# A DLRM tower kernel: one more feature by one-hot products, and another order of batches in the even tile

## The chip, the cores and the metric

The kernel runs on one core of a Trainium2 chip. The metric is the device time in microseconds (us), the median over runs; lower is better. The engines of a core run their own instruction streams and meet at semaphores: TensorE (PE; PEld is its weight load), VectorE (DVE), ScalarE (ACT), GpSimd (POOL) and SyncE (SP), which here only issues DMAs.

## What is computed

For each of 2048 samples, 26 embedding rows of 128 numbers are looked up; with the dense row they give 27 vectors. All pairwise dot products of the 27 and the dense row go through three layers. Cut to what matters:

```python
e = jnp.stack([tbl_0[ids[:, 0]], ..., tbl_25[ids[:, 25]]], axis=1)
sd = jnp.einsum('bfd,bd->bf', e, dense)
ss = jnp.einsum('bfd,bgd->bfg', e, e)
z = jnp.concatenate([dense, sd, ss[:, iu, ju]], axis=1)
h = jnp.concatenate([z, dense], axis=1)
h = jnp.maximum(h @ W_top1 + b_top1, 0.0)
h = jnp.maximum(h @ W_top2 + b_top2, 0.0)
y = h @ W_top3
```

Tables have 1000 or 1250 rows, 12,500 rows, or (one) 125,000. Feature f of the kernel (1 to 26) reads table f - 1; feature 0 is the dense row.

## The kernel before

The samples are 16 tiles of 128. Tiles go in pairs k = 0 to 7: the even tile (u = 0) and the odd tile (u = 1). Pairs 1 to 6 are a hardware loop, pairs 0 and 7 are written out.

A feature of a tile reaches `feats[u]` (embedding number on the partitions, sample and feature along the row) in one of two ways:

- *Gathered* ("cold") features, 19 of them in five `COLD_GROUPS` of 4, 4, 4, 4 and 3: GpSimd fetches their rows with one indirect DMA per feature and tile (`gather`), TensorE transposes a group with the identity (`transposes`), ScalarE copies the PSUM bank to `feats` (`empty_cold`).
- *One-hot* ("hot") features, 7 of them in four `HOT_PAIRS`: the whole table stays in SBUF in chunks of 125 rows, each split into two rounded parts. VectorE compares the row numbers (`hot_ids`, loaded afresh for each pair of tiles) with the row number of each partition and so makes one one-hot matrix per chunk (`make_onehot`, 8 or 10 chunks). TensorE multiplies both parts of each chunk with it (`onehot_products`), for the even and the odd tile of the pair at once (256 columns): 32 products for a pair of features with 8 chunks, 20 for the lone feature 24 with 10 chunks. ScalarE copies the result to both `feats` (`empty_hot`). A one-hot for two features is 516 wide, for one 264.

Both kinds go through the same two PSUM banks `tp0` and `tp1`, used in turn in the order of `BATCHES`: a batch may start when ScalarE has copied the batch two places ahead of it (`bank_free`, `tp_copied`). The one-hots have two slots, also in turn: the third set may be made when TensorE has done the first products, the fourth when it has done the second.

Per tile TensorE then multiplies `feats` with itself (`gram_half`, four batches of 8 into two banks `gp`); VectorE and ScalarE each copy half of every batch to `dots` (`copy_grams`), each bank before it is used again. SyncE packs `dots` into `z[u]` by 11 small DMAs. Layers 1 to 3 of a tile run in the next pair: layer 1 in four chunks between the batches, after the batches that `LAYER1_AFTER` names; layer 2 after the first Gram batch, layer 3 after the third. In the last tile `LAYER1_AFTER_LAST` holds and layer 2 comes ahead of the last two batches.

Every engine has a fixed order. ScalarE: the last Gram copy of the tile before, the dense column (`place_dense`), the batches in order, the four outputs of layer 1 (`relu1`), the Gram copies. VectorE per pair: one-hot sets 3 and 4, the even tile's next row numbers (`next_rows`, which lets GpSimd gather the even tile of the next pair), the even Gram copies with layer 2's outputs in between (`relu2`), one-hot sets 1 and 2 of the next pair, the odd tile's next row numbers, the odd Gram copies.

Of the kernel before, what the change touches and what calls it, by code (L numbers as in the profile page):

```python
# [9 lines left out]

HOT_PAIRS = ((9, 15), (18, 22), (23, 25), (24,))
COLD_GROUPS = ((1, 2, 3, 4), (5, 6, 7, 8), (10, 11, 12, 13), (14, 19, 20, 21), (16, 17, 26))
K = 125

ROWS = 3
# [27 lines left out]
def build(nc, io):  # L45
# [38 lines left out]

    BATCHES = []
    for i in range(NC):
        if i < NH:
            BATCHES.append(("hot", i))  # L90
        BATCHES.append((0, i))
    BATCHES += [(1, i) for i in range(NC)]
    EACH = len(BATCHES) // 2
    assert len(BATCHES) % 2 == 0

    def bank_and_turn(k, kind, i):
        n = BATCHES.index((kind, i))
        return n % 2, EACH * k + n // 2
# [7 lines left out]
    pieces, zrows = pair_pieces(NF)  # L106
    ZC = len(zrows)
    assert ZC == -(-PAIRS // P)
    LAYER1_AFTER = (0, 1, 2, 4)
    LAYER1_AFTER_LAST = (0, 1, 2, 2)  # L110

    QUEUES = ("sp", "act", "pool")
# [15 lines left out]
    with ctx:  # L128
# [98 lines left out]
        def there(t):  # L227

            return not isinstance(t, int) or 0 <= t < TILES
# [126 lines left out]
        def _(dve):  # L356
# [2 lines left out]
            def stage_rows(u, t):  # L359
                copy(idx[u][:, :], ids[:, bass.ds(t * FIELDS, FIELDS)]).then_inc(idx_staged, 1)  # L360

            def make_onehot(k, i):

                v, turn = slot_and_turn(k, i)

                found = hot_ids[0:K, ids_at[i]:ids_at[i + 1]].rearrange("k (r n) -> k r n", r=ROWS)
                found = found[:, :, :wide[i] // ROWS]
                if isinstance(k, int) and k == 0:
                    if i == 0:
                        dve.wait_ge(first_hot_ids_loaded, 16)  # L370
                    else:
                        dve.wait_ge(hot_ids_loaded, 16)
                elif i == 0:
                    dve.wait_ge(hot_ids_loaded, 16 * (k + 1))
                if not isinstance(turn, int) or turn > 0:

                    b, before = bank_and_turn(k, "hot", i - 2) if i > 1 else bank_and_turn(k - 1, "hot", NH - 2 + i)
                    dve.wait_ge(tp_ready[b], before + 1)
                for c in range(chunks[i]):
                    to = onehot[v][:, c * wide[i]:(c + 1) * wide[i]].rearrange("k (r n) -> k r n", r=ROWS)  # L380
                    made = dve.tensor_scalar(to, found, row_of32[0:K, c:c + 1], None, ALU.is_equal)  # L381
                made.then_inc(onehot_ready[v], 1)

            dve.sem_inc(gram_copied_dve, 2)
            dve.wait_ge(first_ids_loaded, 16)
# [47 lines left out]
            def next_ids_and_tiles(k):  # L433
                next_rows(0, k)
                copy_grams(0, 2 * k)
                if there(2 * k + 2):
                    for i in range(2):
                        make_onehot(k + 1, i)
                next_rows(1, k)
                copy_grams(1, 2 * k + 1)  # L440

            def pair0(k):
                for s in range(2):
# [45 lines left out]
        def _(act):  # L489
# [37 lines left out]
            def split_step(s):  # L527

                act.wait_ge(table_loaded[s], 16 * 2)
                copy(table_of(parts[0], s), staged[s]).then_inc(rounded, 1)  # L530

            def pair(k):
                for u in range(2):
                    t = 2 * k + u
                    if isinstance(t, int) and t == 0:
                        for s in range(6):
                            split_step(s)
                        act.wait_ge(dense_loaded, 16)
                    place_dense(u, t)
                    for i in range(NC):  # L540
                        if u == 0 and i < NH:
                            empty_hot(k, i)
                            if isinstance(k, int) and k == 0 and i == 0:
                                for s in range(6, HOT):
                                    split_step(s)
                        if i == NC - 2 and not there(t + 1):
                            relu1(t - 2)
                        empty_cold(k, u, i)
                    if there(t - 2) and there(t + 1):
                        relu1(t - 2)  # L550
                    copy_grams(u, t)
# [13 lines left out]
        def _(pe):  # L565
# [32 lines left out]
            def gram_wait(u, k, t):  # L598

                pe.wait_ge(dense_placed, t + 1)  # L600

                for i in (NC - 2, NC - 1):
                    b, turn = bank_and_turn(k, u, i)
                    pe.wait_ge(tp_copied[b], turn + 1)

            def gram_half(u, t, h):
# [59 lines left out]
            def pair(k):  # L666
                for u in range(2):
                    t = 2 * k + u
                    behind = there(t - 2)
                    for i in range(NC):  # L670
                        if u == 0 and i < NH:
                            onehot_products(k, i)
                        if i == NC - 2 and not there(t + 1):

                            layer2(t - 2)
                        transposes(k, u, i)
                        if i == 0 and behind:
                            layer1_wait(u, k - 1)
                        for c in range(C1):
                            if behind and (LAYER1_AFTER if there(t + 1) else LAYER1_AFTER_LAST)[c] == i:  # L680
                                last = layer1_chunk(u, t - 2, c, h1p[:, c * P:(c + 1) * P])
                                if c == C1 - 1:
                                    last.then_inc(h1_ready, 1)
                    gram_wait(u, k, t)
                    for h in range(HALVES):
                        gram_half(u, t, h)
                        if behind and there(t + 1):

                            if h == 0:
                                layer2(t - 2)  # L690
                            if h == 2:
                                layer3(t - 2)
# [97 lines left out]
```

## Time and profile before

| | us |
|---|---|
| median of 3 runs | 418.92 (417.96 to 420.29) |
| the profiled execution | 419.3, its span 417.5 |
| TensorE busy in the span | 365.6 (88%) |
| VectorE busy | 266.7 (64%) |
| ScalarE busy | 208.5 (50%) |
| GpSimd busy | 294.9 (71%) |
| 16 DMA engines, mean rate | 90 GB/s |

The span is from the first to the last instruction. Busy shares are means over stages; what sets the time is read from the order and the waits of one pair of tiles, which repeats. A wait that has several semaphores is put down to the one that came last. A gather keeps GpSimd busy and is followed by an issue time that counts as idle.

### The profile page before, as it was taken

The numbers are of one execution on the slowest core, as the hardware profiler recorded it, in microseconds if no ns is written. First come the engines' busy times: TensorE is split into PE (matmuls) and PEld (weight loads), VectorE is DVE, ScalarE is ACT, GpSimd is POOL, SyncE is SP. The second block draws the span as 40 slices with busy tenths as digits, with TensorE's granted clock in tenths as the row PEclk, the third lists the DMA queues.
The fourth block names the chain that finished last, engine by engine and source line by source line (L and its number), as shares of the span: only waits on it lengthen the run. The fifth ranks groups of instructions, "written<-read, shape, count | busy, mean of one in ns | idle before, by whom it ended". The sixth has DMA issues, their size and how long they took to land.

```text
span 417.5 us, 8249 instructions
## 1 busy us (share of the span) xinstructions
PE 365.6 (88%) x3058; PEld 354.6 (85%) x3058; DVE 266.7 (64%) x497; ACT 208.5 (50%) x386; POOL 294.9 (71%) x314
## 2 busy tenths in 40 slices
PE   0658837999999998999999998999999998999797
PEld 0657737999889998999889988999889988989696
DVE  5984546935968289735967289735967289725063
ACT  2254645255743584455643583455643583455540
POOL 5877777777777777777777777777777777777110
PEclk9969968899999999999999999999999999999999
DMA  7996122242223322241223322242223322221100
GB/s 201 278 311 206 52 72 58 68 143 55 70 60 68 138 65 60 68 146 51 69 61 82 122 68 58 68 147 51 69 64 99 103 69 57 70 57 52 39 14 7
DMA packets 21248, 37.51 MB, mean 90 GB/s; under 512 B 7465, under 2 KB 13575, under 8 KB 21234
## 3 DMA queue, kind: packets, MB, share of 16 engines
q0 software_dynamic: 9824, 19.97, 17.9%
q1 hardware_dynamic: 11236, 17.29, 13.6%
q8 instruction: 9, 0.15, 0.2%
q10 hardware_dynamic: 174, 0.07, 0.1%
q14 instruction: 5, 0.04, 0.0%
HBM read 34.21 MB, written 0.01 MB: 82 GB/s over the span
## 4 chain that ended last, share of the span: by engine, by line
PE 58%; DVE 19%; POOL 9%; issue 8%; ACT 3%; DMA 1%; DVEq 0%; POOLq 0%
PE tp L583 24%; PE gp L613 19%; DVE onehot L381 14%; POOL rows L323 9%; PE h1p L625 5%; PE h2p L635 4%; DVE dots L345 3%; PE tp L594 3%; ACT feats L494 3%; PE h1p L623 2%; DMA rows<-in_tbl,idx 1%; DVE h L400 1%; PE gp L716 1%; DVE h2w L404 0%; DMA ids_all<-in_ids 0%
## 5 line engine op out<-in xcount | busy, mean ns | idle before, releaser
L323 POOL DMA_INDIRECT rows<-in_tbl,idx x304 | 292.4, 962 | 94.5 <-issue 90.9
L381 DVE TENSOR_SCALAR onehot<-hot_ids,row_of 125x516 fp32r<-125x516 int32 (+1 forms) x272 | 159.3, 659 | 17.8 <-PE tp L583 15.7
L494 ACT ACTIVATE feats<-tp 128x256 f32<-128x256 f32 (+2 forms) x176 | 103.2, 728 | 91.5 <-PE tp L583 80.4
L583 PE MATMUL tp<-onehot,table_part 125*128 125x256 f32 x928 | 123.6, 293 | 22.9 <-DVE table_part L430 19.2
L583 PEld LDWEIGHTS tp<-onehot,table_part 125*128 125x128 f32 x928 | 117.4, 198 | 24.4 <-issue 23.7
L613 PE MATMUL gp<-feats 128*123 128x104 f32 x1024 | 122.1, 275 | 15.9 <-ACT feats L494 9.1
L613 PEld LDWEIGHTS gp<-feats 128*123 128x123 f32 x1024 | 116.0, 191 | 20.3 <-issue 13.3
L494 ACT ACTIVATE dots<-gp 27x208 f32<-27x208 f32 x128 | 76.4, 597 | 85.5 <-PE gp L613 84.7
L345 DVE COPY dots<-gp 27x208 f32<-27x208 f32 x128 | 74.1, 579 | 68.5 <-PE gp L613 67.1
L594 PE MATMUL tp<-ident,rows 128*128 128x128 f32 x304 | 47.0, 277 | 9.0 <-ACT feats L494 4.3
L625 PE MATMUL h1p<-z,w1z 126*128 126x128 f32 x360 | 50.0, 274 | 0.0
L594 PEld LDWEIGHTS tp<-ident,rows 128*128 128x128 f32 x304 | 34.5, 142 | 13.6 <-issue 5.7
L625 PEld LDWEIGHTS h1p<-z,w1z 126*128 126x128 f32 x360 | 45.0, 191 | 0.0
L360 DVE COPY idx<-ids_all 128x26 int32 (+1 forms) x16 | 3.3, 205 | 49.2 <-PE tp L594 46.7
L635 PE MATMUL h2p<-h,w 128*128 128x128 f32 x248 | 30.8, 277 | 1.6 <-ACT h L514 1.2
L635 PEld LDWEIGHTS h2p<-h,w 128*128 128x128 f32 x248 | 29.0, 192 | 1.8 <-ACT h L514 1.4
L623 PE MATMUL h1p<-dense,w1d 128*128 (+1 forms) x120 | 23.2, 275 | 0.0
L623 PEld LDWEIGHTS h1p<-dense,w1d 128*128 128x128 f32 x120 | 18.1, 191 | 0.0
L514 ACT ACTIVATE h<-h1p,vectors 128x128 f32<-128x128 f32 x56 | 15.8, 370 | 0.8 <-PE h1p L625 0.7
L400 DVE TENSOR_SCALAR h<-h2p,vectors 128x128 f32<-128x128 f32 x30 | 9.2, 347 | 7.0 <-PE h2p L635 6.8
L259 POOL DMA_DIRECT2D z<-dots x3 | 1.8, 611 | 16.3 <-ACT dots L494 16.3
L494 ACT ACTIVATE feats<-dense 128x128 f32 (+1 forms) x16 | 7.2, 452 | 0.2
(38 smaller groups left out, 53.9 us busy)
## 6 DMA issues: line engine op xcount, KB each, us to landing
hot_ids<-in_hot_ids SPq DMA_DIRECT2D x7, 912.0 KB
rows<-in_tbl,idx POOLq DMA_INDIRECT x304, 2.5
rows<-in_tbl SPq DMA_DIRECT2D x2, 448.0 KB
dots<-in_tbl SPq DMA_DIRECT2D x2, 448.0 KB
w1z<-in_W_pairs SPq DMA_DIRECT2D x1, 768.0 KB, 9.5
hot_ids<-in_hot_ids SPq DMA_DIRECT2D x1, 652.5 KB
dense<-in_dense_by_tile SPq DMA_DIRECT2D x1, 640.0 KB, 4.0
z<-dots SPq DMA_DIRECT2D x16, 39.0 KB
```

The source lines that it names most:

```text
L323: pool.indirect_dma_start(rows[u][:, row_at[f] * D:(row_at[f] + 1) * D], None, io[f"tbl_{f - 1}"][:, :], bass.IndirectOffsetOnAxis(idx[u][ ...
L345: last = copy(dst[:, h * HALF:(h + 1) * HALF, :, j], src[j * PAD:j * PAD + NF, :, j * (NF - 1):(j + 1) * (NF - 1)])
L381: made = dve.tensor_scalar(to, found, row_of32[0:K, c:c + 1], None, ALU.is_equal)
L400: dve.tensor_scalar(h2[:, c * P:(c + 1) * P], h2p[:, c * P:(c + 1) * P], b2[:, c:c + 1], 0.0, ALU.add, ALU.max).then_inc(h2_relu, 1)
L494: return act.activation(dst, src, ACT.Copy)
L514: act.activation(h1[:, c * P:(c + 1) * P], h1p[:, c * P:(c + 1) * P], ACT.Relu, bias=b1[:, c:c + 1]).then_inc(h1_relu, 1)
L583: last = pe.matmul(tp[b][:, m * 2 * P:(m + 1) * 2 * P], part[:, rows_at:rows_at + D], onehot[v][:, hots:hots + 2 * P], start=c == 0 and n ...
L594: last = pe.transpose(tp[b][:, m * P:(m + 1) * P], rows[u][:, row_at[f] * D:(row_at[f] + 1) * D], ident[:, :])
L613: last = pe.matmul(gp[h % 2][0:P - PAD + NF, c * P:c * P + PER * (NF - 1)], feats[u][:, b * PAD:(b + PER - 1) * PAD + NF], batch[:, b:b + ...
L623: pe.matmul(out, w1d[:, c * P:(c + 1) * P], dense[:, bass.ds(t * P, P)], start=True, stop=False)
L625: last = pe.matmul(out, w1z[0:zrows[q], q * N1 + c * P:q * N1 + (c + 1) * P], z[u][0:zrows[q], q * P:(q + 1) * P], start=False, stop=q == ...
L635: last = pe.matmul(out, w2[:, q * N2 + c * P:q * N2 + (c + 1) * P], h1[:, q * P:(q + 1) * P], start=q == 0, stop=q == C1 - 1)
```

## The change

- Feature 21 (1250 rows, 10 chunks) moves from the gathered group (14, 19, 20, 21) to the lone one-hot feature 24. There are 18 gathered and 8 one-hot features; the fourth one-hot pair takes 40 products on 10 one-hots 516 wide.
- The even tile's batches come in another order: before one-hot pair, group, one-hot pair, group, and so on with two groups at the end; now two groups, one-hot pair, group, one-hot pair, ending with the fourth one-hot pair. Banks are still used in turn.
- Layer 1's chunks stand after batches 1, 3, 8 and 8 of the even tile and 1, 2, 3 and 4 of the odd one (counted from 0); before it was after groups 0, 1, 2 and 4 in both. In the last tile layer 2 comes after all transposes.
- VectorE makes 11 of the next pair's 16 one-hots ahead of the odd tile's Gram copies and 5 behind them; before all 16 stood ahead.
- At the start, tile 0's dense column is placed after four table splits instead of six.

```diff
-HOT_PAIRS = ((9, 15), (18, 22), (23, 25), (24,))
-COLD_GROUPS = ((1, 2, 3, 4), (5, 6, 7, 8), (10, 11, 12, 13), (14, 19, 20, 21), (16, 17, 26))
+HOT_PAIRS = ((9, 15), (18, 22), (23, 25), (21, 24))
+COLD_GROUPS = ((1, 2, 3, 4), (5, 6, 7, 8), (10, 11, 12, 13), (14, 19, 20), (16, 17, 26))
...
+    OF_EVEN = [(0, 0)]
+    for i in range(NH):
+        OF_EVEN += [(0, i + 1), ("hot", i)]
+    OF_TILE = OF_EVEN, [(1, i) for i in range(NC)]
+    BATCHES = OF_TILE[0] + OF_TILE[1]
...
-    LAYER1_AFTER = (0, 1, 2, 4)
+    LAYER1_AFTER = (1, 3, 8, 8), (1, 2, 3, 4)
...
                 copy_grams(0, 2 * k)
                 if there(2 * k + 2):
-                    for i in range(2):
-                        make_onehot(k + 1, i)
+                    make_onehot(k + 1, 0)
+                    make_onehot(k + 1, 1, 0, 3)
                 next_rows(1, k)
                 copy_grams(1, 2 * k + 1)
+                if there(2 * k + 2):
+                    make_onehot(k + 1, 1, 3)
...
-                        for s in range(6):
+                        for s in range(4):
                             split_step(s)
...
-                for i in (NC - 2, NC - 1):
-                    b, turn = bank_and_turn(k, u, i)
+                for kind, i in OF_TILE[u][-2:]:
+                    b, turn = bank_and_turn(k, kind, i)
                     pe.wait_ge(tp_copied[b], turn + 1)
...
-                    for i in range(NC):
-                        if u == 0 and i < NH:
+                    after = LAYER1_AFTER[u] if there(t + 1) else LAYER1_AFTER_LAST
+                    for n, (kind, i) in enumerate(OF_TILE[u]):
+                        if kind == "hot":
                             onehot_products(k, i)
-                        if i == NC - 2 and not there(t + 1):
-
-                            layer2(t - 2)
-                        transposes(k, u, i)
-                        if i == 0 and behind:
+                        else:
+                            transposes(k, u, i)
+                        if n == after[0] and behind:
                             layer1_wait(u, k - 1)
...
+                    if not there(t + 1):
+                        layer2(t - 2)
                     gram_wait(u, k, t)
```

TensorE's rows in the loop, from the start of the even tile to its second one-hot products, before (L583 are one-hot products, L594 transposes of gathered rows, L623 and L625 a chunk of layer 1, `tp_copied0` ScalarE's copy of the bank):

```order
L569 REGISTER_ALU [waits onehot_ready0]
L583 MATMUL tp<-onehot,table_part 128x256 [waits tp_copied0]
L583 MATMUL tp<-onehot,table_part 128x256 x31
L594 MATMUL tp<-ident,rows 128x128 [waits tp_copied1,gathered0_0]
L594 MATMUL tp<-ident,rows 128x128 x3
L623 ISA [waits packed0]
L623 MATMUL h1p<-dense,w1d 128x128
L625 MATMUL h1p<-z,w1z 128x128 x3
L569 REGISTER_ALU [waits onehot_ready1]
L583 MATMUL tp<-onehot,table_part 128x256 [waits tp_copied0]
```

The same place in the changed kernel:

```order
L604 MATMUL tp<-ident,rows 128x128 [waits tp_copied0]
L604 MATMUL tp<-ident,rows 128x128 x3
L604 MATMUL tp<-ident,rows 128x128 [waits tp_copied1,gathered0_1]
L604 MATMUL tp<-ident,rows 128x128 x3
L633 ISA [waits packed0]
L633 MATMUL h1p<-dense,w1d 128x128
L635 MATMUL h1p<-z,w1z 128x128 x3
L579 REGISTER_ALU [waits onehot_ready0]
L593 MATMUL tp<-onehot,table_part 128x256 [waits tp_copied0]
L593 MATMUL tp<-onehot,table_part 128x256 x31
```

The tile now begins with two groups of transposes, and the first products use the bank that the first group has just written.

TensorE's rows from the third one-hot products to the first Gram product (L613) of the even tile, before:

```order
L583 MATMUL tp<-onehot,table_part 128x256 x31
L594 MATMUL tp<-ident,rows 128x128 [waits tp_copied1,gathered0_2]
L594 MATMUL tp<-ident,rows 128x128 x3
L623 MATMUL h1p<-dense,w1d 128x128
L625 MATMUL h1p<-z,w1z 128x128 x3
L569 REGISTER_ALU [waits onehot_ready1]
L583 MATMUL tp<-onehot,table_part 128x256 [waits tp_copied0]
L583 MATMUL tp<-onehot,table_part 128x256 x19
L594 MATMUL tp<-ident,rows 128x128 [waits tp_copied1,gathered0_3]
...
L594 MATMUL tp<-ident,rows 128x128 [waits tp_copied0]
...
L613 MATMUL gp<-feats 123x104 [waits gram_copied_act,gram_copied_dve]
```

And in the changed kernel:

```order
L604 MATMUL tp<-ident,rows 128x128 [waits tp_copied1,gathered0_3]
L604 MATMUL tp<-ident,rows 128x128 x2
L579 REGISTER_ALU [waits onehot_ready0]
L593 MATMUL tp<-onehot,table_part 128x256 [waits tp_copied0]
L593 MATMUL tp<-onehot,table_part 128x256 x31
L604 MATMUL tp<-ident,rows 128x128 [waits tp_copied1,gathered0_4]
L604 MATMUL tp<-ident,rows 128x128 x2
L579 REGISTER_ALU [waits onehot_ready1]
L593 MATMUL tp<-onehot,table_part 128x256 [waits tp_copied0]
L593 MATMUL tp<-onehot,table_part 128x256 x39
L633 MATMUL h1p<-dense,w1d 128x128
```

Ahead of the third and of the fourth products there is now one group of three transposes and no chunk of layer 1; two chunks follow the fourth.

VectorE's rows in the loop from the even tile's last Gram copy to the odd tile's first, before (onehot0 and onehot1 are the two slots):

```order
L345 COPY dots<-gp1 27x8x26 x2
...
L381 TENSOR_SCALAR onehot0<-hot_ids,row_of32 125x516 x8
L378 REGISTER_ALU
L381 TENSOR_SCALAR onehot1<-hot_ids,row_of32 125x516 x8
L414 REGISTER_ALU
L360 ISA
L360 COPY idx1<-ids_all 128x26
L420 ISA
L345 COPY dots<-gp0 27x8x26 x2
```

And in the changed kernel, on to the end of the loop:

```order
L384 TENSOR_SCALAR onehot0<-hot_ids,row_of32 125x516 x8
L380 REGISTER_ALU
L384 TENSOR_SCALAR onehot1<-hot_ids,row_of32 125x516 x3
L418 REGISTER_ALU
L362 ISA
L362 COPY idx1<-ids_all 128x26
L424 ISA
L347 COPY dots<-gp0 27x8x26 x2
...
L347 COPY dots<-gp1 27x8x26 x2
L384 TENSOR_SCALAR onehot1<-hot_ids,row_of32 125x516 x5
```

Five one-hots have moved from ahead of the odd tile's Gram copies to behind them.

## Rows read from the trace of the kernel before

**Rows 1.** Groups by line, GpSimd's gathers; xcount | busy us, mean ns | idle before, releasers.
```profile
L323 POOL DMA_INDIRECT rows<-in_tbl,idx x304 | 292.4, 962 | 94.5 <-issue 90.9 <-DVE idx L360 3.6
```

**Rows 2.** Timeline of TensorE, an even tile; start us, us, engine, line, operation, [idle before <-releaser].
```profile
167.29 4.00 PE L583 MATMUL tp<-onehot,table_part 125*128 125x256 f32 x32
171.13 0.60 PE L594 MATMUL tp<-ident,rows 128*128 128x128 f32 x4
171.57 0.39 PE L623 MATMUL h1p<-dense,w1d 128*128 x2
...
172.47 4.06 PE L583 MATMUL tp<-onehot,table_part 125*128 125x256 f32 x32
...
182.87 2.65 PE L583 MATMUL tp<-onehot,table_part 125*128 125x256 f32 x20
185.36 0.60 PE L594 MATMUL tp<-ident,rows 128*128 128x128 f32 x4
186.21 0.55 PE L594 MATMUL tp<-ident,rows 128*128 128x128 f32 x3 [0.25 <-ACT feats L494]
...
187.97 1.94 PE L613 MATMUL gp<-feats 128*123 128x104 f32 x16 [0.31 <-ACT feats L494]
```

**Rows 3.** Timeline of TensorE, the odd tile behind it and the next pair's start.
```profile
196.91 0.60 PE L594 MATMUL tp<-ident,rows 128*128 128x128 f32 x4
...
199.85 0.63 PE L594 MATMUL tp<-ident,rows 128*128 128x128 f32 x4
...
203.93 1.94 PE L613 MATMUL gp<-feats 128*123 128x104 f32 x16 [0.75 <-ACT feats L494]
...
209.91 1.97 PE L613 MATMUL gp<-feats 128*123 128x104 f32 x16 [0.53 <-DVE dots L345]
...
212.32 1.97 PE L613 MATMUL gp<-feats 128*123 128x104 f32 x16 [0.31 <-DVE dots L345]
214.06 2.13 PE L583 MATMUL tp<-onehot,table_part 125*128 125x256 f32 x16
```

**Rows 4.** Timeline of TensorE, tile 1 and the start of pair 1.
```profile
50.40 1.04 PE L594 MATMUL tp<-ident,rows 128*128 128x128 f32 x8
53.28 0.63 PE L594 MATMUL tp<-ident,rows 128*128 128x128 f32 x4 [1.84 <-ACT feats L494]
...
58.70 0.90 PE L594 MATMUL tp<-ident,rows 128*128 128x128 f32 x3 [3.89 <-DMA rows<-in_tbl,idx]
60.66 9.29 PE L613 MATMUL gp<-feats 128*123 128x104 f32 x64 [1.05 <-issue]
...
72.25 5.49 PE L583 MATMUL tp<-onehot,table_part 125*128 125x256 f32 x32 [2.30 <-DVE w1d L461]
```

**Rows 5.** Timeline of VectorE, the one-hot sets 3 and 4, and 1 and 2.
```profile
171.33 9.31 DVE L381 TENSOR_SCALAR onehot<-hot_ids,row_of 125x516 fp32r<-125x516 int32 x18 [2.50 <-PE tp L583]
...
198.15 10.57 DVE L381 TENSOR_SCALAR onehot<-hot_ids,row_of 125x516 fp32r<-125x516 int32 x16
```

**Rows 6.** Timeline of ScalarE, copies of batches to feats.
```profile
171.33 2.03 ACT L494 ACTIVATE feats<-tp 128x256 f32<-128x256 f32 x3 [2.00 <-PE tp L583]
...
198.63 2.99 ACT L494 ACTIVATE feats<-tp 128x512 f32<-128x512 f32 x3
201.85 1.74 ACT L494 ACTIVATE feats<-tp 128x256 f32<-128x256 f32 x4 [0.23 <-PE tp L594]
```

**Rows 7.** Timeline of ScalarE and of TensorE, the last tile.
```profile
389.98 1.14 ACT L514 ACTIVATE h<-h1p,vectors 128x128 f32<-128x128 f32 x4 [0.73 <-PE h1p L625]
...
391.18 2.05 PE L635 MATMUL h2p<-h,w 128*128 128x128 f32 x16 [1.23 <-ACT h L514]
393.06 0.93 PE L594 MATMUL tp<-ident,rows 128*128 128x128 f32 x7
395.58 7.10 PE L613 MATMUL gp<-feats 128*123 128x104 f32 x64 [1.59 <-ACT feats L494]
```

**Rows 8.** The page's slices, granted clock of TensorE in tenths, 40 slices of the span.
```profile
PEclk9969968899999999999999999999999999999999
```

More of the change, by code:

```diff
@@ L83, in build @@
     row_at = {f: i for i, f in enumerate(cold)}
-    BATCHES = []
-    for i in range(NC):
[L89 to L92, printed above, removed]
+    OF_EVEN = [(0, 0)]
+    for i in range(NH):
+        OF_EVEN += [(0, i + 1), ("hot", i)]
+    assert NC == NH + 1
+    OF_TILE = OF_EVEN, [(1, i) for i in range(NC)]
+    BATCHES = OF_TILE[0] + OF_TILE[1]
     EACH = len(BATCHES) // 2
@@ L360, in stage_rows, with make_onehot @@
                 copy(idx[u][:, :], ids[:, bass.ds(t * FIELDS, FIELDS)]).then_inc(idx_staged, 1)
-            def make_onehot(k, i):
+            def make_onehot(k, i, first=0, end=None):
                 v, turn = slot_and_turn(k, i)
@@ L378, in make_onehot @@
                     dve.wait_ge(tp_ready[b], before + 1)
-                for c in range(chunks[i]):
+                end = chunks[i] if end is None else end
+                for c in range(first, end):
                     to = onehot[v][:, c * wide[i]:(c + 1) * wide[i]].rearrange("k (r n) -> k r n", r=ROWS)
                     made = dve.tensor_scalar(to, found, row_of32[0:K, c:c + 1], None, ALU.is_equal)
-                made.then_inc(onehot_ready[v], 1)
+                if end == chunks[i]:
+                    made.then_inc(onehot_ready[v], 1)
             dve.sem_inc(gram_copied_dve, 2)
@@ L539, in pair @@
                     place_dense(u, t)
-                    for i in range(NC):
-                        if u == 0 and i < NH:
+                    for kind, i in OF_TILE[u]:
+                        if kind == "hot":
                             empty_hot(k, i)
@@ L545, in pair @@
                                     split_step(s)
+                            continue
                         if i == NC - 2 and not there(t + 1):
@@ L548, in pair @@
                         empty_cold(k, u, i)
+                        if isinstance(t, int) and t == 0 and i == 1:
+                            for s in range(4, 6):
+                                split_step(s)
                     if there(t - 2) and there(t + 1):
@@ L669, in pair @@
                     behind = there(t - 2)
-                    for i in range(NC):
-                        if u == 0 and i < NH:
+                    after = LAYER1_AFTER[u] if there(t + 1) else LAYER1_AFTER_LAST
+                    for n, (kind, i) in enumerate(OF_TILE[u]):
+                        if kind == "hot":
                             onehot_products(k, i)
-                        if i == NC - 2 and not there(t + 1):
-                            layer2(t - 2)
-                        transposes(k, u, i)
-                        if i == 0 and behind:
+                        else:
+                            transposes(k, u, i)
+                        if n == after[0] and behind:
                             layer1_wait(u, k - 1)
                         for c in range(C1):
-                            if behind and (LAYER1_AFTER if there(t + 1) else LAYER1_AFTER_LAST)[c] == i:
+                            if behind and after[c] == n:
                                 last = layer1_chunk(u, t - 2, c, h1p[:, c * P:(c + 1) * P])
```

## The prediction

> **What bounds the kernel now.** I read the pace of each engine first, then TensorE's timeline of one steady pair of tiles, then the engines that it waits for. GpSimd is never free while it gathers: each of the 304 gathers costs 292.4 + 90.9 us of work and issue over 304, so 1.26 us, and of waiting for row numbers there is only 3.6 us in all [rows 1]. A pair of tiles is 38 gathers, about 47.6 us. TensorE goes from one pair's first one-hot product to the next one's in 214.06 - 167.29 = 46.77 us [rows 2, 3]. So the two run at nearly the same pace, and the reader is to ask which of them the end hangs on. The one wait of TensorE for gathered rows of any size is in tile 1, 3.89 us at 58.70 [rows 4]; in the steady pair its waits name ScalarE's copies and VectorE's copies, and none is over 0.8 us [rows 2, 3]. TensorE sets the end; GpSimd would follow if TensorE got faster. Nothing that is taken from GpSimd shortens the span by itself.
>
> **Part 1, the work that changes engine.** Feature 21 costs TensorE 20 more products per pair of tiles and spares it two transposes. 20 products took 182.87 to 185.36, 2.49 us, 32 took 3.84 [rows 2]; I take 2.4 for the 20 more. A group of four transposes takes 0.44 (171.13 to 171.57) [rows 2], so three take 0.33: -0.2 per pair. GpSimd goes from 38 to 36 gathers, 45.3 us per pair; no gain by the argument above. VectorE makes 34 wide one-hots per pair where it made 24 wide and 10 narrow. 16 wide ones took 10.57, 0.66 each; 18 mixed took 9.31, so the ten narrow ones 0.40 each [rows 5]: +2.6 us. VectorE is idle a good part of the pair, so the question is where they fall.
>
> The Trainium skill (TensorE: Matmul & The Clock Gate, Back-to-back issue gap) puts a 256-column product at 262 cycles, 109 ns at 2.4 GHz. By it 20 more would cost 2.2 us per pair; the row's 0.12 us each is what the sum uses.
>
> **Part 2, the even tile with its new order,** followed from the start of its first transposes (time 0). T is a group of four transposes, c one chunk of layer 1, 0.90 (171.57 to 172.47) [rows 2].
> - T0, T1, c: at 1.78 TensorE is ready for the first 32 products. They go to the bank that T0 wrote, so ScalarE must have copied T0. ScalarE still has the last products of the tile before and the dense column to copy. In the odd tile this very sequence is in the trace: T at 196.91, ScalarE's copies of it from 198.63, and the transposes that reuse the bank at 199.85, 2.94 later [rows 3, 6]; in tile 1, where nothing lies between, 53.28 - 50.40 = 2.88 with a wait of 1.84 shown [rows 4]. So the products begin at 2.94: **a wait of 1.2**. They end at 6.78.
> - T2 and c to 8.12, second products to 11.96, T3 (three) to 12.29. The third products need the same bank as the second, copied by ScalarE: it starts 0.20 after the products' end (171.13 to 171.33) and needs about 1.1 for two 256-wide copies (three copies in 2.03, of which the 512-wide one takes 0.93 by three in 2.99) [rows 2, 6], and 0.1 to the next matmul: 13.40. Before, T and c (1.34) lay there and nearly hid it; now 0.33 does: **a wait of 1.1**. The third products end at 17.24, T4 at 17.57.
> - The fourth products need ten one-hots of VectorE. It may begin the third set only when the first products are done, 6.78 + 0.20, and both sets are now 18 x 0.66 = 11.9: 18.86, with 0.1 to the product 18.96. **A wait of 1.4.** (Without it ScalarE's copy of the third products would hold TensorE to 18.68, a wait of 1.1.) Before, the same two sets took 9.31, 171.33 to 180.64, and were needed at 182.87: 2.2 of slack [rows 2, 5], which the slower one-hots and the shorter work between the sets use up.
> - 40 products, 4.86, to 23.82; the two chunks of layer 1 now kept for the end, 1.80, to 25.62. They hide the copies of the fourth products (23.82 + 1.4), so the 0.25 and 0.31 us waits of before [rows 2] go.
>
> Before, the stretch took 187.97 - 167.29 = 20.68 [rows 2]. **Even tile: +4.9**, 2.2 of it work, 3.7 new waits, about -0.9 removed waits and small gaps. Its Gram products cost the same 8.94 as before (187.97 to 196.91) [rows 2, 3].
>
> **Part 3, the odd tile.** T0, T1, c to 1.78, then T2 at 2.94 as before, since it was ScalarE that set it: the chunk that stood ahead of T2 now stands behind, and comes as wait here. T2, c, T3, c, T4, c end at 6.74, and ScalarE's copies of T4 (0.9 behind a start at about 6.1) let the Gram products begin at about 7.1, against 203.93 - 196.91 = 7.02 before [rows 3]. The Gram products took 214.06 - 203.93 = 10.13, because VectorE came to its first copy late, behind 16 one-hots (198.15 to 208.72) [rows 3, 5]. Now 11 stand there, to 1.24 + 7.3 = 8.5 from the tile's start, and the first Gram batch is ready at 7.1 + 2.0. The wait of 0.53 at 209.91 and its neighbours go, and the stretch takes the even tile's 8.94. The five one-hots moved behind take 3.3 and are ready at about 4.6 of the next even tile, needed at 8.1: hidden. **Odd tile: -1.1.**
>
> The reload of the hot row numbers waits for the last one-hots, at 19 of the pair now; VectorE wants them at 25.6 + 8.9 + 1.2, 36, so 17 us lie between. Packing for layer 1 is asked for one chunk later than before. Both stay hidden.
>
> **Part 4, the ends.** Pairs 1 to 6 are steady: 6 x (4.9 - 1.1) = +22.8. Pair 7 pays the even tile's +4.9. In the last tile layer 2 no longer stands ahead of the last transposes. Before: layer 2 from 391.18, transposes at 393.06, Gram at 395.58 after ScalarE's copies. Now ScalarE goes from layer 1's outputs (389.98 + 1.14) straight to the copies, 1.7 for four (201.85), done at 392.9, while layer 2 runs to 393.06: **-2.5** [rows 6, 7]. Pair 0: the fourth one-hots and products delay tile 0 by some 2.6 + 2.4 = 5; tile 1 then has no 3.89 wait for its rows, and its 64 Gram products, 9.29 at a lowered clock against 7.10 elsewhere, may run at full clock [rows 4, 7]. -1 to +5, I take 0. Of GpSimd's two gathers fewer the start gets at most 2.5, within that.
>
> **The sum.** The profiled run took 419.3 (span 417.5 and 1.8 around it), 0.4 above the median 418.92. 419.3 + 22.8 + 4.9 - 2.5 + 0 = 444.5; against the median 444.1. Forecast 444, +6%.
>
> **Rivals.**
> A. *The new waits are not there*, since ScalarE and VectorE run ahead more than I take: then a pair changes by +2.2 work, -1.2 odd waits and -0.9 even ones, 0.1, and the end gives -2.5: about 418. Against it: the 1.84 wait at 53.28 [rows 4]. Half the waits would give 430.
> B. *GpSimd's pace is what sets the end.* Then 16 gathers less give 16 x 1.26 = 20 us: 399. For it: no idle GpSimd and a pace a little slower than TensorE's; against it: no wait for its rows after tile 1.
> C. *The clock falls.* The granted clock stands at nine tenths or more in every slice from about 84 us on [rows 8]. It was low after idle times of 3.89 and 2.30 us: the 32 products at 72.25 took 5.49 instead of 3.84, 1.65 more [rows 2, 4]. Three waits over 1 us within 18 us might do the same: 7 x 1.65 = 12, 456. Against it: after waits of 1.23 and 1.59 the last tile's 64 products took 7.10, full speed [rows 7].
> The Trainium skill (TensorE: Matmul & The Clock Gate, A second HAM failure mode: psum-queue depth-cycling) says that small idle times between groups of matmuls that cycle through PSUM banks can make the clock swing between its two levels; by that rule rival C comes true, and this trace so far speaks against it.
> D. *The waits have another size*: hot copies and T0's copy each 0.3 more or less, 3 x 7 x 0.3 = +-6: 438 to 450, the likeliest case's own range.
>
> **Chances.** Forecast with D 0.77; waits half or less without being gone 0.06; A 0.06; B 0.04; C 0.07. The range reaches from half the waits to beyond D: 430 to 452. Faster by over 0.5% (about what can be told from no change here): B and half of A's lower side, 0.06. Within 0.5%: 0.05. Slower: 0.89.
>
> **What would show it.** Right: a pair of 50 to 51 us on TensorE; waits of about 1.2 at the first product of the even tile and of 1.1 at the third set (ScalarE), of 1.4 at the fourth (VectorE); none for VectorE in the odd tile's Gram products; GpSimd idle for some microseconds per pair. Wrong: a pair under 48, waits for gathered rows, or a granted clock under full in the steady part.

## The result, and the profile after

The changed kernel takes 446.73 us (446.61 to 449.61, 4 runs), the one before 418.44 us in the same comparison. The ratio is 1.068, 95% interval 1.065 to 1.072: slower by 28 us. The profiled run's span grew from 417.5 to 444.9.

First one steady pair of tiles on TensorE, as in [rows 2] and [rows 3] (timeline; start us, us, engine, line, operation, count, idle before with its releaser; L593 are the one-hot products, L604 the transposes, L623 the Gram products; in the traces further down the same three stand at L583, L594 and L613, or at L587, L598 and L617):

```profile
176.63 1.04 PE L604 MATMUL tp<-ident,rows 128*128 128x128 f32 x8
...
179.68 4.04 PE L593 MATMUL tp<-onehot,table_part 125*128 125x256 f32 x32 [1.12 <-ACT feats L500]
183.56 0.60 PE L604 MATMUL tp<-ident,rows 128*128 128x128 f32 x4
...
184.89 4.06 PE L593 MATMUL tp<-onehot,table_part 125*128 125x256 f32 x32
188.79 0.49 PE L604 MATMUL tp<-ident,rows 128*128 128x128 f32 x3
190.09 4.03 PE L593 MATMUL tp<-onehot,table_part 125*128 125x256 f32 x32 [0.81 <-ACT feats L500]
...
195.82 4.99 PE L593 MATMUL tp<-onehot,table_part 125*128 125x256 f32 x40 [1.37 <-DVE onehot L384]
...
202.44 1.86 PE L623 MATMUL gp<-feats 128*123 128x104 f32 x16
...
211.31 1.04 PE L604 MATMUL tp<-ident,rows 128*128 128x128 f32 x8
...
214.19 0.63 PE L604 MATMUL tp<-ident,rows 128*128 128x128 f32 x4 [0.95 <-ACT feats L500]
...
218.49 1.94 PE L623 MATMUL gp<-feats 128*123 128x104 f32 x16 [0.34 <-ACT feats L500]
...
227.43 1.04 PE L604 MATMUL tp<-ident,rows 128*128 128x128 f32 x8
```

From one pair's start to the next is 227.43 - 176.63 = 50.80 us, against 46.77 before. The even tile up to its Gram products takes 25.81 (20.68 before), with waits ahead of the first, third and fourth products. The odd tile takes 16.12 (17.15 before): its Gram products, 218.49 to 227.43, are back at 8.94, and no wait names VectorE in them.

VectorE's timeline in that pair, which answers to [rows 5]:

```profile
178.11 3.39 DVE L384 TENSOR_SCALAR onehot<-hot_ids,row_of 125x516 fp32r<-125x516 int32 x5
183.76 11.94 DVE L384 TENSOR_SCALAR onehot<-hot_ids,row_of 125x516 fp32r<-125x516 int32 x18 [2.26 <-issue]
...
212.53 7.28 DVE L384 TENSOR_SCALAR onehot<-hot_ids,row_of 125x516 fp32r<-125x516 int32 x11
```

The 18 one-hots begin at 183.76, 0.20 after the first products, and end at 195.70; the fourth products start 0.12 later. The five one-hots that moved are done at 181.50, 3.39 ahead of the second products.

GpSimd's waits for row numbers (us in total, times, longest), to be compared with [rows 1]:

```profile
POOL rows L325 <- DVE idx L362: 31.7, 12, 4.5
```

It now waits 31.7 us for row numbers, 3.6 before, and its last gather starts at 394.40, 50 us ahead of the end. The time that was taken from it lies idle.

The start of the kernel on TensorE's timeline, as in [rows 4]:

```profile
44.13 6.52 PE L593 MATMUL tp<-onehot,table_part 125*128 125x256 f32 x40 [4.12 <-DVE onehot L384]
51.93 7.10 PE L623 MATMUL gp<-feats 128*123 128x104 f32 x64 [1.27 <-issue]
...
65.22 8.66 PE L623 MATMUL gp<-feats 128*123 128x104 f32 x64 [1.08 <-issue]
76.20 1.09 PE L604 MATMUL tp<-ident,rows 128*128 128x128 f32 x8 [2.32 <-DVE w1d L467]
```

Pair 1 begins at 76.20, 3.95 later than before (72.25). In VectorE's timeline, what stands ahead of the fourth products:

```profile
36.02 1.49 DVE L434 TENSOR_TENSOR table_part<-dense,table_part 125x1280 fp32r<-125x1280 f32 x1
37.42 6.67 DVE L384 TENSOR_SCALAR onehot<-hot_ids,row_of 125x516 fp32r<-125x516 int32 x10
```

The ten one-hots took 4.04 before. The first row is the second of two table splits: in pair 0 VectorE splits the tables of the third and of the fourth one-hot pair right ahead of their one-hots, and the fourth pair has two tables now where it had one. That is another 1.4 us (36.02 to 37.42) on the same chain.

At the very start TensorE now waits 14.80 and 6.70 us for gathered rows, since two groups stand first. Before, it waited 12.84 and 6.31 there for table splits. The new order with feature 21 gathered, further down, has the same two waits for rows and begins pair 1 at 71.93, so no loss shows from them.

The busy time by stretches gives the granted clock of the start, the number ahead of the DMA share (1.00 is 2.4 GHz, 0.50 would be 1.2; what lies between is a mean of the two levels over the stretch):

```profile
44.00:51.00 7.00, 6.52 (x40) 6.32 (x40) 0.17 (x2) 0.31 (x1) 5.28 (x6) 0.76 0.63 208
...
65.00:74.00 9.00, 8.66 (x64) 8.52 (x64) 4.27 (x9) 3.85 (x8) 6.87 (x8) 0.81 0.24 62
74.00:80.00 6.00, 3.80 (x32) 3.77 (x33) 5.96 (x10) 3.61 (x5) 4.48 (x6) 1.00 0.28 74
```

The last tile, as in [rows 7]; the first row is the start of the last tile in the kernel before, the others are the changed kernel's:

```profile
384.64 0.60 PE L594 MATMUL tp<-ident,rows 128*128 128x128 f32 x4
...
414.60 0.60 PE L604 MATMUL tp<-ident,rows 128*128 128x128 f32 x4
...
419.77 0.82 PE L604 MATMUL tp<-ident,rows 128*128 128x128 f32 x6
421.17 2.05 PE L645 MATMUL h2p<-h,w 128*128 128x128 f32 x16 [0.57 <-ACT h L520]
423.06 7.03 PE L623 MATMUL gp<-feats 128*123 128x104 f32 x64
```

Here the Gram products begin 8.46 after the tile's first transposes, before 10.94 (384.64 to 395.58). From the last Gram products to the end of the span is 21.8 us, 21.9 before.

Where the 27.4 us of span lie, from the pairs' starts (pairs 2 and 7 begin at 125.84 and 379.93, before at 120.53 and 354.89): pair 0 +3.95; pair 1 49.64 against 48.3, +1.4; pairs 2 to 6 254.1 against 234.4, +19.7; pair 7 with the end 65.0 against 62.6, +2.4.

### The profile page after: what moved, and what is told of

Its sections match the earlier page's. It is cut to its first block, busy times and chain, and to the rows that moved or that the text cites. A ratio compares the mean times of both kernels' runs of the same rounds, so it can differ in the third digit from the quotient of the medians.

```text
span 444.9 us, 8524 instructions
## 1 busy us (share of the span) xinstructions
PE 377.3 (85%) x3202; PEld 367.3 (83%) x3202; DVE 291.9 (66%) x498; ACT 216.6 (49%) x387; POOL 280.5 (63%) x298
## 4 chain that ended last, share of the span: by engine, by line
PE 56%; DVE 26%; issue 8%; ACT 5%; DMA 2%; POOL 2%; DVEq 0%; ACTq 0%; POOLq 0%
PE gp L623 26%; DVE onehot L384 23%; PE tp L593 12%; PE h2p L645 6%; PE h1p L635 5%; ACT feats L500 4%; PE tp L604 3%; POOL rows L325 2%; PE h1p L633 2%; DMA rows<-in_tbl,idx 2%; DVE dots L347 2%; ACT dots L500 1%; DVE table_part L434 1%; PE gp L727 1%; PE h2p L658 0%
## 5 line engine op out<-in xcount | busy, mean ns | idle before, releaser
L325 POOL DMA_INDIRECT rows<-in_tbl,idx x288 | 278.0, 965 | 115.8 <-issue 84.1
L384 DVE TENSOR_SCALAR onehot<-hot_ids,row_of 125x516 fp32r<-125x516 int32 x272 | 181.0, 738 | 17.6 <-issue 11.3
L500 ACT ACTIVATE feats<-tp 128x256 f32<-128x256 f32 (+2 forms) x176 | 105.7, 728 | 125.7 <-PE tp L593 102.7
L593 PE MATMUL tp<-onehot,table_part 125*128 125x256 f32 x1088 | 140.0, 288 | 27.1 <-DVE onehot L384 13.6
L593 PEld LDWEIGHTS tp<-onehot,table_part 125*128 125x128 f32 x1088 | 133.6, 193 | 32.5 <-ACT feats L500 22.5
L347 DVE COPY dots<-gp 27x208 f32<-27x208 f32 x128 | 77.8, 608 | 111.1 <-PE gp L623 110.2
L623 PE MATMUL gp<-feats 128*123 128x104 f32 x1024 | 119.3, 273 | 4.4 <-issue 2.4
L623 PEld LDWEIGHTS gp<-feats 128*123 128x123 f32 x1024 | 115.0, 190 | 5.8 <-issue 5.8
L500 ACT ACTIVATE dots<-gp 27x208 f32<-27x208 f32 x128 | 79.8, 623 | 68.4 <-PE gp L623 67.6
L604 PE MATMUL tp<-ident,rows 128*128 128x128 f32 x288 | 43.6, 278 | 32.7 <-DMA rows<-in_tbl,idx 21.5
L604 PEld LDWEIGHTS tp<-ident,rows 128*128 128x128 f32 x288 | 33.2, 143 | 35.4 <-issue 28.0
L434 DVE TENSOR_TENSOR table_part<-dots,table_part 125x1024 fp32r<-125x1024 f32 (+1 forms) x3 | 3.8, 1309 | 4.5 <-ACT table_part L500 4.5
```

Source lines behind the costliest of these rows:

```text
L325: pool.indirect_dma_start(rows[u][:, row_at[f] * D:(row_at[f] + 1) * D], None, io[f"tbl_{f - 1}"][:, :], bass.IndirectOffsetOnAxis(idx[u][ ...
L347: last = copy(dst[:, h * HALF:(h + 1) * HALF, :, j], src[j * PAD:j * PAD + NF, :, j * (NF - 1):(j + 1) * (NF - 1)])
L500: return act.activation(dst, src, ACT.Copy)
L593: last = pe.matmul(tp[b][:, m * 2 * P:(m + 1) * 2 * P], part[:, rows_at:rows_at + D], onehot[v][:, hots:hots + 2 * P], start=c == 0 and n ...
L604: last = pe.transpose(tp[b][:, m * P:(m + 1) * P], rows[u][:, row_at[f] * D:(row_at[f] + 1) * D], ident[:, :])
L623: last = pe.matmul(gp[h % 2][0:P - PAD + NF, c * P:c * P + PER * (NF - 1)], feats[u][:, b * PAD:(b + PER - 1) * PAD + NF], batch[:, b:b + ...
```

## The experiments

The theory is the prediction's: TensorE sets the end; the move of feature 21 brings its own work, longer one-hot chains on VectorE and wider copies on ScalarE, and the new order puts less work between the places that wait. Rivals: the order alone is to blame; GpSimd's pace sets the end; each wait counts for itself, so that taking its cause away gives it back in full.

**Feature 21 alone, old order.**

```diff
-HOT_PAIRS = ((9, 15), (18, 22), (23, 25), (24,))
-COLD_GROUPS = (..., (14, 19, 20, 21), (16, 17, 26))
+HOT_PAIRS = ((9, 15), (18, 22), (23, 25), (21, 24))
+COLD_GROUPS = (..., (14, 19, 20), (16, 17, 26))
```

> The kernel before with feature 21 made by one-hot products, and nothing else: the old order of batches, the old places of layer 1, all 16 one-hots ahead of the odd tile's Gram copies. Theory W (the feature's work and the waits on two banks and on VectorE's one-hots cost it, in either order): the fourth products need their one-hots at 15.58 after the first ones start and have them at 3.84 + 0.2 + 11.9 + 0.1 = 16.0, the group behind them waits 1.1 for their wide copies, a pair takes 50.2 us and the kernel about 443, much as the whole change. Rival O (the new order makes the waits): the feature alone costs its 2.2 us of work per pair, 49.0 and 436. Rival G (the gathers' pace sets the end): 16 gathers less, about 399.

446.5 us, ratio 1.066 (1.063 to 1.070): as slow as the whole change, without any of the new order. (That the two totals agree is in part chance: the rest of the change costs about as much as it saves, as the table further down shows.) Its fourth products in pair 0, then its steady pair on TensorE:

```profile
40.85 7.75 PE L583 MATMUL tp<-onehot,table_part 125*128 125x256 f32 x40 [2.86 <-DVE onehot L381]
...
195.00 4.96 PE L583 MATMUL tp<-onehot,table_part 125*128 125x256 f32 x40 [0.32 <-DVE onehot L381]
...
201.08 0.55 PE L594 MATMUL tp<-ident,rows 128*128 128x128 f32 x3 [0.79 <-ACT feats L494]
202.74 1.94 PE L613 MATMUL gp<-feats 128*123 128x104 f32 x16 [0.22 <-ACT feats L494]
...
224.84 1.97 PE L613 MATMUL gp<-feats 128*123 128x104 f32 x16 [1.01 <-DVE dots L345]
227.25 1.97 PE L613 MATMUL gp<-feats 128*123 128x104 f32 x16 [0.31 <-DVE dots L345]
...
252.90 1.94 PE L613 MATMUL gp<-feats 128*123 128x104 f32 x16 [0.22 <-ACT feats L494]
```

252.90 - 202.74 = 50.16 per pair, 50.2 expected. The waits for the one-hots (0.32) and for the wide copies (0.79 ahead of the last transposes) are there in the old order too. Pair 1 begins at 77.09, so the late start is the feature's as well. GpSimd's 16 gathers fewer brought no gain; 399 did not come.

**The changed kernel with feature 21 gathered again.** The two lines above, the other way. The new order, the split one-hots and the last tile's change all stay.

> The changed kernel with feature 21 gathered again and 24 alone: new order, new places of layer 1, one-hots split 11 and 5, last tile changed. Theory W: waits of 1.1 for ScalarE ahead of the first, third and fourth products, none for VectorE's one-hots, the odd tile 0.9 shorter than before: a pair takes 48.2 us, the kernel 427 to 430. Rival O (the order costs the most of the change's 28 us): over 435. Rival that the order helps by itself, since the odd tile's waits go: 412 to 416.

423.8 us, ratio 1.013 (1.009 to 1.016). Somewhat less than expected as a total; the pair was to take 48.2 and takes 47.97 (tile starts at 216.17 and 264.14):

```profile
219.23 4.02 PE L593 MATMUL tp<-onehot,table_part 125*128 125x256 f32 x32 [1.13 <-ACT feats L500]
...
229.60 4.02 PE L593 MATMUL tp<-onehot,table_part 125*128 125x256 f32 x32 [0.70 <-ACT feats L500]
...
234.74 2.63 PE L593 MATMUL tp<-onehot,table_part 125*128 125x256 f32 x20 [0.79 <-ACT feats L500]
```

All three waits are ScalarE's here and none is VectorE's, as expected with narrow one-hots. Pair 1 begins at 71.93. Order and split together cost 1.2 per pair, and the last tile hands 2.5 back (its Gram products begin 8.48 after its first transposes). Per pair the feature alone costs 3.4, the rest of the change alone 1.2, both 4.0. What the order costs without the split's gain follows below.

**The split of the one-hots alone,** in the kernel before: 11 ahead of the odd tile's Gram copies, 5 behind.

```diff
-                    for i in range(2):
-                        make_onehot(k + 1, i)
+                    make_onehot(k + 1, 0)
+                    make_onehot(k + 1, 1, 0, 3)
                 next_rows(1, k)
                 copy_grams(1, 2 * k + 1)
+                if there(2 * k + 2):
+                    make_onehot(k + 1, 1, 3)
```

> The kernel before with only the one-hots split, 11 ahead of the odd tile's Gram copies and 5 behind. If TensorE's own pace were all that counts, each pair is 1.2 shorter and the kernel takes 418.5 - 7 x 1.2 = 410. Theory P (the gathers run at 47.6 us per pair and hold TensorE as soon as it is faster than that): the last gather still lands at about 390.9, TensorE waits for rows in the late pairs, and only the some 3 us between that landing and the last tile's Gram start are won: 415.5.

417.9 us, ratio 0.998 (0.996 to 1.000), where 410 would be the gain of seven pairs. The early pairs do run at 139.96 - 94.44 = 45.52, by the starts of the even tile's Gram products. Then the gathers have been caught up with (timeline of TensorE):

```profile
248.03 0.55 PE L598 MATMUL tp<-ident,rows 128*128 128x128 f32 x3 [2.25 <-DMA rows<-in_tbl,idx]
```

Behind tile 1 TensorE waits four times for rows, 1.23, 2.25, 2.28 and 2.31 us, before never, and the last pairs go at 374.47 - 326.86 = 47.61 us, which is 38 gathers. This is GpSimd's pace as a bound. It is 0.8 us slower than the pair of the kernel before, which is not held by it only because its rows had been gathered far enough ahead. I expected 415.5; that was 2.4 too low, since the gathers' pace binds earlier, in pairs in the middle, and the last tile then waits in its old place (1.59 for ScalarE).

**The last tile's change alone,** in the kernel before.

```diff
-                        if i == NC - 2 and not there(t + 1):
-                            layer2(t - 2)
                         transposes(k, u, i)
...
+                    if not there(t + 1):
+                        layer2(t - 2)
                     gram_wait(u, k, t)
```

> The kernel before with only the last tile's layer 2 moved behind its last two groups of transposes. Theory: the wait of 1.59 and 0.9 of the transposes are hidden behind ScalarE's copies and layer 2, the last Gram products start 2.5 earlier, 416.0. Rival (the last rows land at 390.9, so the transposes cannot move much earlier than that): a smaller gain, 417.

416.9 us, ratio 0.996 (0.994 to 0.998). On TensorE the last Gram products begin 8.45 after the tile's first transposes (382.95), 10.94 before: the 2.5 are there, the median moved by 1.8.

```profile
389.04 0.55 PE L594 MATMUL tp<-ident,rows 128*128 128x128 f32 x3 [0.32 <-DMA rows<-in_tbl,idx]
389.51 2.05 PE L635 MATMUL h2p<-h,w 128*128 128x128 f32 x16
391.40 7.03 PE L613 MATMUL gp<-feats 128*123 128x104 f32 x64
```

The rival's wait for the last rows shows at 0.32.

**Both of these together.**

> The kernel before with the split and the last tile's change, seven one-hot features and the old order. Theory P (the gathers' pace sets the late pairs): the last rows land some 2.5 after the last gather's start, near 390, then transposes, layer 2 and Gram at about 392.5: 416, no more than the last tile's change alone. Rival (the two add up, 0.8 and 1.8): 415 or less.

416.7 us, ratio 0.995 (0.992 to 0.998), the lowest median of all, though not to be told from the last tile's change alone. Behind tile 1 TensorE waits four times for rows, 5.9 us together, the last time 1.26 at 389.94; what the split takes from a pair comes back in these waits.

**Feature 21, old order, with the split and the last tile's change.**

> The old order with feature 21 by one-hot products, and with the split of the one-hots and the last tile's change. With 18 gathers per tile GpSimd has time, so what the split takes away stays away, unlike where 19 are gathered: the waits of 1.0 and 0.3 in the odd tile's Gram products go, 48.8 per pair against 50.15, and 2.5 at the end: 446.5 - 9.1 - 2.5 = 435. Rival (the one-hots moved behind are late for the next pair's second products): 440 or more.

439.7 us, ratio 1.050 (1.044 to 1.056), so 6.8 less than the feature alone where 11.5 was expected. The pair is 250.15 - 200.90 = 49.25. The waits for VectorE in the odd tile are gone (1.3 us), but 0.8 of them came back ahead of the fourth products:

```profile
225.45 4.02 PE L587 MATMUL tp<-onehot,table_part 125*128 125x256 f32 x32
...
242.36 5.00 PE L587 MATMUL tp<-onehot,table_part 125*128 125x256 f32 x40 [1.12 <-DVE onehot L382]
```

In the old order the first products stand at the pair's very start and are over 3.85 later, at 229.30. VectorE still has a Gram copy and the five moved one-hots to do then. Its timeline has all 23 one-hots in one stretch from 227.00 to 242.23, where the 18 of the third and fourth set alone could have begun at 229.5; the fourth products start at 242.36. So the chain to the fourth products starts late. In the new order two groups and a chunk stand in front, the first products begin 3.05 later, and the moved one-hots are done in time; I had not seen this link between the parts of the change. The rival named the second products; it was the fourth that were late.

This run differs from the changed kernel only in the order of the batches with its places of layer 1, and in where tile 0's dense column is placed. Together with the changed kernel, that kernel with feature 21 gathered, and the run just above, it divides the slowdown. Medians in us, all four kernels with the split and with the last tile's change:

| | old order | new order |
|---|---|---|
| seven one-hot features | 416.7 | 423.8 |
| eight | 439.7 | 446.7 |

The feature costs 23 us in either order, the new order costs 7 with either number of features. By the ratios to the kernel before it is 0.055 and 0.056 for the feature, 0.018 and 0.019 for the order. (With seven features in the old order GpSimd's pace holds the late pairs, so TensorE's own cost of the order there is larger than 7.) The feature alone came out at 446.5 because it lacks both the 7 that the order costs and the 6.8 that the split and the last tile's change save. The new order is no help in any of these runs.

**Layer 1's chunks put into ScalarE's waits,** in the changed kernel.

```diff
-    LAYER1_AFTER = (1, 3, 8, 8), (1, 2, 3, 4)
+    LAYER1_AFTER = (1, 1, 5, 8), (1, 2, 3, 4)
```

> The changed kernel with layer 1's chunks of the even tile after batches 1, 1, 5 and 8, so one more chunk lies in ScalarE's wait at the even tile's start and one in the wait ahead of the third products. If ScalarE's bank copies alone held TensorE, 0.9 would be won at each place, a pair of 49.0 us and 434. Theory N (nested: VectorE's 18 one-hots run from the end of the first products to the start of the fourth and are as long as all that lies between): the fourth products still start 12.2 after the first end, only what is left at the end of the tile changes, a pair of 50.4 and 444.

449.3 us, ratio 1.068 (1.061 to 1.075), no different from the changed kernel. The pair is 256.36 - 205.69 = 50.67.

```profile
233.89 4.02 PE L593 MATMUL tp<-onehot,table_part 125*128 125x256 f32 x32 [0.25 <-ACT feats L500]
...
239.05 4.04 PE L593 MATMUL tp<-onehot,table_part 125*128 125x256 f32 x32 [0.70 <-ACT feats L500]
...
244.27 4.03 PE L593 MATMUL tp<-onehot,table_part 125*128 125x256 f32 x32
...
250.02 5.00 PE L593 MATMUL tp<-onehot,table_part 125*128 125x256 f32 x40 [1.40 <-DVE onehot L384]
```

Two waits of ScalarE have been filled (1.12 to 0.25, 0.81 to none), one new one has opened (0.70), and the end has not moved. Waits named ScalarE in the trace, some 0.9 us of work put into each of two, won 0.1 per pair.

**Four one-hots fewer in the fourth set,** in the changed kernel; the results of features 21 and 24 are left partly undone.

```diff
-                for c in range(first, end):
+                for c in range(first + 4 if i == NH - 1 else first, end):
```

> The changed kernel in which the fourth set makes 6 of its 10 one-hots (the first four chunks keep an older one, so features 21 and 24 come out false); TensorE's work is the same. It takes 2.6 us from VectorE's chain. If the chain alone held the fourth products, the wait of 1.37 would go: 49.4 per pair, 436. Theory N (ScalarE's copies of the third products hold the same bank nearly as long, to 18.7 against 19.0): 50.5 per pair, 444.5; the wait ahead of the fourth products is then put down to ScalarE, about 1.1.

440.6 us, ratio 1.051 (1.045 to 1.058), 6.1 less than the changed kernel, against 2 expected. The pair fell to 246.81 - 196.55 = 50.26, and ScalarE is at once next in line:

```profile
235.06 4.02 PE L593 MATMUL tp<-onehot,table_part 125*128 125x256 f32 x32 [0.81 <-ACT feats L500]
...
240.20 4.99 PE L593 MATMUL tp<-onehot,table_part 125*128 125x256 f32 x40 [0.79 <-ACT feats L500]
```

The larger part came from the start: pair 1 begins at 71.90, not 76.20. VectorE's chain in pair 0 is the cause of the late start:

```profile
40.84 4.99 PE L593 MATMUL tp<-onehot,table_part 125*128 125x256 f32 x40 [1.51 <-DVE onehot L384]
```

The wait there is 1.51 instead of 4.12, and the 40 products take 4.99 instead of 6.52. The additional table split, 1.4 us, is still in that chain; no run took it away by itself.

**One copy for each one-hot result instead of two;** the odd tile's one-hot features are left stale from pair 1 on.

```diff
-                for u in range(2):
+                for u in range(2 if isinstance(k, int) and k == 0 else 1):
```

> The changed kernel in which ScalarE, from pair 1 on, copies the one-hot results only for the even tile (the odd tile keeps stale columns, so its results are false), one copy in place of two, about 0.5 less before each bank is free. If ScalarE's copies set the waits, the waits ahead of the third and the fourth products fall by 0.5 each: 49.8 per pair. Theory N (the fourth products wait for VectorE's chain anyway): the wait ahead of the third falls from 0.81 to 0.3, the one ahead of the fourth grows from 1.37 to about 1.9, and the pair stays at 50.8.

The pair is 254.71 - 203.91 = 50.80, to the hundredth that of the changed kernel. The wait ahead of the third products went from 0.81 to 0.37 and the one ahead of the fourth from 1.37 to 1.93:

```profile
241.82 4.02 PE L593 MATMUL tp<-onehot,table_part 125*128 125x256 f32 x32 [0.37 <-ACT feats L500]
...
248.10 4.99 PE L593 MATMUL tp<-onehot,table_part 125*128 125x256 f32 x40 [1.93 <-DVE onehot L384]
```

The median of this run is 450.7, ratio 1.075 (1.067 to 1.082), so no faster in any case.

**Both, fewer one-hots and one copy.**

> Both at once: 6 of the fourth set's 10 one-hots and one copy for each one-hot result. Theory N: with both gone the fourth products start at about 17.7 after the tile's start in place of 19.0, a pair of 49.5, more than the two apart give together (0.3 and 0.0). If the two effects simply added up: 50.5.

432.9 us, ratio 1.032 (1.025 to 1.040). The fourth products start 17.62 after the tile's start (219.54), 17.7 expected, and hardly wait:

```profile
237.16 5.01 PE L593 MATMUL tp<-onehot,table_part 125*128 125x256 f32 x40 [0.36 <-ACT feats L500]
```

The pair is 243.78 - 194.48 = 49.30, 1.5 less than the changed kernel's; apart the two gave 0.54 and 0.00. They are two chains side by side from the first products to the fourth, and TensorE waits for the longer one.

## Why the prediction was right, point by point

Forecast 444, range 430 to 452, measured 446.7.

- *What bounds the kernel*: TensorE's own order with its waits, GpSimd just behind. 16 gathers fewer brought no gain; rival B (399) did not come. That GpSimd's pace is a bound close behind was shown by the split alone: 45.5 us per pair for a while, then 47.6.
- *Even tile*: forecast 25.62 to the Gram products, measured 25.81. The waits were forecast at 1.2, 1.1 and 1.4 and are 1.12, 0.81 and 1.37. The middle one was taken too large as idle time, but the third products started 13.46 after the tile's start, 13.40 forecast: the trace counts idle time only from the end of the last transpose (0.49 for the three, not the 0.33 to the next start that I took).
- *Odd tile*: forecast 16.04, measured 16.12. The transposes that reuse a bank came 2.88 after the start, 2.94 forecast, and all five moved one-hots were hidden.
- *Steady pairs*: six pairs were to bring 22.8 and brought 21.1. Pair 1 gave less. There was no wait at its first products, since ScalarE had placed the dense column while TensorE waited for VectorE; and they ran in 3.86 (78.02 to 81.88) at full clock, where before they took 5.33 (72.25 to 77.58) at a lowered one, 0.72 in the stretch 72 to 78:

```profile
72.00:78.00 6.00, 5.75 (x36) 5.75 (x37) 5.40 (x9) 0.22 (x1) 4.60 (x5) 0.72 0.29 79
```

- *Last tile*: -2.5 forecast, 10.94 to 8.46 measured.
- *Start*: the term that was mis-sized. I took 0 from a span of -1 to +5, in the belief that tile 1's wait for its rows and its low clock would absorb 5 us. The wait for rows went, but the start came out at +3.95. The 5 us left out the additional table split, 1.4 us on the same chain. Behind the 4.12 of waiting for the fourth one-hot set the granted clock was 0.76 and the 40 products took 6.52, where they take 4.99 in the steady part; and tile 1's Gram products ran at 0.81 in 8.66, little better than before, though no wait of 3.89 stood ahead of them. Four one-hots fewer brought pair 1 to 71.90; the changed kernel with feature 21 gathered had it at 71.93, the feature alone at 77.09. So it is the feature's chain on VectorE, and nothing of the order.
- *The total* is closer than its terms, and that is luck: the forecast took the start 3.95 too low and pair 1 2.4 too high (+3.8 against +1.4), and most of this cancels.
- *Rival A* (no waits) and *rival C* fell. Waits of 1.12 and 1.37 us stand in each steady pair, and the 32 products behind the first take 3.88 (179.68 to 183.56), as before. (Rival C's price of 1.65 set the 5.49 of busy time against 3.84 from start to start; from start to start both ways it is 5.33 - 3.84 = 1.5.) The granted clock of the slices:

```profile
PEclk9999899999999999999999999999999999999999
```

It stays at nine tenths or more from the sixth slice on. The small idle times between groups of matmuls that the Trainium skill names as a cause of a swinging clock (TensorE: Matmul & The Clock Gate, A second HAM failure mode: psum-queue depth-cycling) did not make it swing in the steady pairs; in pair 0, behind an idle time of 4.12 us, the clock did fall.

One thing the prediction did not say: it laid the extra time mostly on new waits in the new order (3.7 of 4.9 in the even tile), and so one may read it as saying that the order costs most. By the four kernels in the table the feature costs 23 us and the order 7. The waits of the even and the odd tile were right for this kernel, but the sum was not a division between the parts, since in the old order the same chains find other places to wait.

## What to carry to other kernels

When several engines run chains side by side between two meeting points, price the chains from meeting to meeting, not the waits: here 0.9 us of work put into each of two waits won 0.1, one copy less won nothing, and only shortening both chains gave 1.5. Before work is moved off an engine, look whether anything waits for it; GpSimd had no idle time and yet its 20 us were worth nothing: its rows came ahead of TensorE in every pair behind tile 1, though its own pair was 0.8 us the longer, and then TensorE's pair became 4 us longer. When a change has several parts, run them in all combinations that matter: one part alone (446.5) gave the right total for the wrong reason. Look at the written-out first round too: a chain that hides in the steady loop can stand bare there, and the clock pays a second time.

## What the runs showed that I had not expected

- A wait in the first pair cost more than its length: 40 products took 4.99 behind 1.51 us of idle time, but 6.52 behind 4.12, 6.40 behind 3.64 (the run with one copy) and 7.75 behind 2.86 (the feature alone, granted clock 0.62 from 40 to 49 us). The longer wait is not always the dearer one.
- Tile 1's 64 Gram products ran slow in every version, 8.7 to 10.3 us in the profiles, whether the wait of 3.89 for rows stood ahead of them or not (changed kernel: waits of 1.86, 0.27, 0.45 and 1.08 ahead, then 8.66). What lowers the clock there was not settled.
- The split of VectorE's one-hots is worth 1.3 us of waits per pair in the old order with eight one-hot features but won 0.9, since the moved one-hots delay the next chain. In the new order, with two groups in front, they delay nothing; even so its pair is the longer one, 50.80 against 49.25.
- The lowest median is the kernel before with the split and the last tile's change, 416.7, half a per cent under the one before.
